# Gated attention kernel: squares of the keys moved from ScalarE to GpSimd and VectorE, half of the transposed tiles copied by VectorE, one SyncE store moved forward

## The chip, the cores and the metric

The kernel runs on one NeuronCore of a Trainium2 chip. The metric is the device time of one execution in microseconds (us), from three runs. TensorE is called PE here, VectorE DVE, ScalarE ACT, GpSimd POOL, SyncE SP.

## The reference, cut to what matters

The program is a stack of eight blocks on x of shape (4, 512, 512). Only one stage is touched. It does the third attention block (16 heads of 128, keys and values from a context of 512 tokens) and, interleaved with it, the state recurrence of the fourth one, whose inputs were made earlier.

```python
def _L2_xattn_ref(hidden_states, encoder_hidden_states, Wq, Wk, Wv, Wo, gq, gk):
    q = (hidden_states @ Wq).reshape(B, Sq, H, D)            # H = 16, D = 128
    k = (encoder_hidden_states @ Wk).reshape(B, Skv, H, D)
    v = (encoder_hidden_states @ Wv).reshape(B, Skv, H, D)
    q = rmsnorm(q, gq)        # x * rsqrt(mean(square(x), -1) + eps) * g
    k = rmsnorm(k, gk)
    scores = jnp.einsum('bqhd,bkhd->bhqk', q, k) * scale
    attn = jax.nn.softmax(scores, axis=-1)
    out = jnp.einsum('bhqk,bkhd->bqhd', attn, v)
    return out.reshape(B, Sq, H * D) @ Wo

# of the fourth block, the recurrence, per channel and for 16 states:
state = state * exp(d * A) + (d * u) * b ;  y = sum over states of state * c
```

## The kernel before

The stage is `l2_xattn`. It runs 16 units u = 0 to 15: four batches by four groups of four heads. Every engine has one instruction stream in which the work of unit u (scores, softmax, values, output) is mixed by hand with the preparation of unit u + 1 (keys, queries, values: written `(u + 1, ...)`) and with 16 steps n of the recurrence. There is no dynamic order: an instruction that waits holds up all that stands behind it on its engine.

**PSUM.** `l2_jobs` (L1693) lists every PSUM result as a job with the engine that empties it. The job with index k goes to bank k mod 7, and PE may write it only after the job seven places ahead of it in the list has been emptied (`Ring`). So the list has to stand in the order of PE's stream, and each swap in it changes who waits for whom. Bank 7 collects the sum over states.

**Keys.** For the next unit PE makes four tiles of 128 tokens by 512 (`k{u}_{t}`). ACT squares each head of a tile with a running sum (L2002), copies the tile to `k_tok`, POOL makes the inverse norms (`key_norms`, L2231), ACT multiplies each head of each tile by its norm (L1993), and PE turns `k_tok` (`keys_turned`) at the end of the unit.

**Probabilities.** For each head h PE makes four score tiles `s{u}_{h}_{t}`; DVE takes the maxima (L2090) and the bias (L2097), ACT the exponentials (L1976), DVE the normalisation (L2103, L2106), PE turns them (`pt{u}_{h}_{n}`), ACT copies the four turned tiles to `probs_t` (for h = 3 DVE copies two of them; the copy helper is L212), and PE forms the values `pv{u}_{h}`.

**Recurrence.** A step s = 16 u + n needs `row_b(s)` and `row_c(s)`, each a DMA on SP's queue (L1799, L1805) into one of three buffers. POOL makes inflow(s) (L2263), which may start when scan(s - 3) is done; it works two steps ahead of its n, so that its step n = 3 makes the inflow of state 5. ACT makes decay(s) (L2033). DVE runs scan(s) (L2156) and gather(s), the product with row_c (L2165). POOL adds two states to one (`add_pair`, L2272), and PE adds the pair to bank 7 (`collect`, L1929). `collect(u, m)` needs the pair of states 2m and 2m + 1. When all eight pairs are in, DVE's `skip_term` (L2171) reads the bank in the next unit, between gather 2 and the maxima of head 1, and SP stores it (`store_y`, L1793).

**SP.** In unit u SP issues in each step n first what its `if` lines name and then row_b for state n + 2 and row_c for state n. Step 3 loads `wo`, step 5 stores y of the unit before, step 8 loads `dt`, `u_in` and `wk`.

Of the kernel before, what the change touches and what calls it, by code (L numbers as in the profile page):

```python
# [9 lines left out]
ALU = mybir.AluOpType  # L10
# [1683 lines left out]
def l2_jobs():  # L1694

    jobs = []
    for u in range(-1, NU):
        pre, on = u + 1 < NU, u >= 0

        def score(h):  # L1700
            return [(f"s{u}_{h}_{t}", "act") for t in range(ST)] if on else []

        def turn(h):
            return [(f"pt{u}_{h}_{n}", "dve" if h == 3 and n % 2 else "act") for n in range(ST)] if on else []

        def value(h):
            return [(f"pv{u}_{h}", "act")] if on else []

        def query(h):
            return [(f"q{u + 1}_{h}", "act")] if pre else []  # L1710

        jobs += score(0)
        if (u + 1) % G2 == 0 and pre:
            jobs += [(f"xt{(u + 1) // G2}_{c}", "act" if c % 2 else "dve") for c in range(DC)]
        jobs += [(f"k{u + 1}_{t}", "act") for t in range(ST)] if pre else []
        jobs += score(1) + query(0) + turn(0) + query(1) + value(0) + turn(1) + score(2) + value(1) + query(2)
        jobs += turn(2) + score(3) + query(3) + value(2)
        jobs += [(f"ssq{u + 1}", "dve")] if pre else []
        jobs += turn(3) + value(3)
        jobs += [(f"v{u + 1}_{t}", "act") for t in range(ST)] if pre else []  # L1720
        jobs += [(f"kt{u + 1}_{h}", "dve") for h in range(4)] if pre else []
        jobs += [(f"out{u}_{t}", "dve") for t in range(ST)] if on else []
    return jobs


def l2_xattn(nc, g, a):

    with Phase(nc, "l2x") as ph:
# [21 lines left out]
        y_bank = g["psum"][:, 7, :]  # L1750
        (gains_in, gain_done, ctx_in, wk_in, wv_in, wq_in, wo_in, k_squared, k_norm, k_scaled, q_ms, q_norm,
         pool_steps, max_ready, bias_ready, inv_ready, probs_ready) = [sem(n) for n in (
             "gains_in", "gain_done", "ctx_in", "wk_in", "wv_in", "wq_in", "wo_in", "k_squared", "k_norm",
             "k_scaled", "q_ms", "q_norm", "pool_steps", "max_ready", "bias_ready", "inv_ready", "probs_ready")]
# [18 lines left out]
        def _(sp):  # L1773
# [49 lines left out]
            for u in range(NU):  # L1823
                for n in range(NS):
# [6 lines left out]
                    if n == 3 and u >= 1:  # L1831
                        ring.wait_filled(sp, 0, f"out{u - 1}_{ST - 1}")
                        weight(wo, "l2_wo", u, wo_in, rows=True)
                    if n == 5 and u >= 1:
                        store_y(u - 1)
                    if n == 8 and u + 1 < NU:
                        load_dt(u + 1)
                        load_u(u + 1)
# [13 lines left out]
        def _(pe):  # L1852
# [62 lines left out]
            def keys_turned(u):  # L1915
                if u < NU:
                    pe.wait_ge(k_scaled, (u + 1) * ST * 4)
                    for h in range(4):
                        ring.wait_for(pe, 0, free=f"kt{u}_{h}")
                        ring.fill(transpose_group(pe, bank(f"kt{u}_{h}"), [k_tok[:, t, h * P:(h + 1) * P]  # L1920
                                                                           for t in range(ST)], g["ident"][:]))
# [10 lines left out]
            for u in range(-1, NU):  # L1932
# [16 lines left out]
                query(u + 1, 2)  # L1949
                collect(u, 2)  # L1950
                turn(u, 2)
                score(u, 3)
                query(u + 1, 3)
# [15 lines left out]
        def _(act):  # L1969
# [16 lines left out]

            def key_scale(u, t):
                if u < NU:
                    act.wait_ge(k_norm, u + 1)
                    ring.wait_for(act, 0, drained=[f"k{u}_{t}"])  # L1990
                    for h in range(4):
                        tile = k_tok[:, t, h * P:(h + 1) * P]
                        act.activation(tile, tile, ACT.Copy, scale=norms[:, u % 2, 3, h, t:t + 1]).then_inc(k_scaled, 1)  # L1993

            def context(u, n, out):
                if u < NU:
                    for t in range(ST):
                        ring.wait_filled(act, 0, f"{n}{u}_{t}")
                        if n == "k":
                            for h in range(4):  # L2000
                                cols = slice(h * P, (h + 1) * P)
                                act.activation(k_sq[:, t % 2, cols], bank(f"k{u}_{t}")[:, cols], ACT.Square,  # L2002
                                               accum_out=norms[:, u % 2, 2, h, t:t + 1]).then_inc(k_squared, 1)
                            act.wait_ge(k_squared, (u * ST + t + 1) * 4)
                        copy(act, "act", ring, f"{n}{u}_{t}", out[:, t, :], bank(f"{n}{u}_{t}"))
# [8 lines left out]
            def turn(u, h):  # L2014
                if u >= 0:
                    for n in (0, 2) if h == 3 else range(ST):
                        ring.wait_filled(act, 0, f"pt{u}_{h}_{n}")
# [18 lines left out]
            for u in range(-1, NU):  # L2036
# [13 lines left out]
                value(u, 0)  # L2050
                key_scale(u + 1, 0)
                decays(u, 6)
# [4 lines left out]
                value(u, 1)  # L2057
                key_scale(u + 1, 1)
                query(u + 1, 2)
                decays(u, 9)  # L2060
                turn(u, 2)
                exponent(u, 3)
                decays(u, 10)
                query(u + 1, 3)
                key_scale(u + 1, 2)
                decays(u, 11)
                value(u, 2)
                key_scale(u + 1, 3)
                decays(u, 12)
# [8 lines left out]
        def _(dve):  # L2078
# [36 lines left out]
            def x_turned(u):  # L2115
                if u % G2 == 0 and u < NU:
                    for c in (0, 2):
                        job = f"xt{u // G2}_{c}"
                        ring.wait_filled(dve, 0, job)
                        copy(dve, "dve", ring, job, xt[:, c, :], bank(job))  # L2120

            def query_norms(u):
# [51 lines left out]
            for u in range(-1, NU):  # L2174
# [14 lines left out]
                gather(u, 3)  # L2189
                scan(u, 4)  # L2190
                normalise(u, 1)
                gather(u, 4)
                scan(u, 5)
                gather(u, 5)
                scan(u, 6)
                gather(u, 6)
                scan(u, 7)
                gather(u, 7)
# [5 lines left out]
                scan(u, 9)  # L2204
                gather(u, 9)
                maxima(u, 3)
                biases(u, 3)
                scan(u, 10)
                normalise(u, 3)
                gather(u, 10)  # L2210
                scan(u, 11)
                gather(u, 11)
                query_norms(u + 1)
                turn(u, 3)
                scan(u, 12)
                gather(u, 12)
# [12 lines left out]
        @blk.gpsimd  # L2229
        def _(pool):  # L2230
            def key_norms(u):  # L2231
                if u < NU:
                    n = norms[:, u % 2]
                    pool.wait_ge(k_squared, (u + 1) * ST * 4)
                    pool.tensor_tensor(n[:, 3], n[:, 2], g["inv_p"][:].rearrange("p (h t) -> p h t", h=4), ALU.mult
# [38 lines left out]
            for u in range(-1, NU):  # L2274
                for n in range(NS):
                    inflows(u, n)
                    add_pair(u, n - 1)
                    if n == 3:
                        key_norms(u + 1)
                    if n == 13 and u % G2 == 1:  # L2280
# [945 lines left out]
```

## Time and profile before

| | us |
|---|---|
| median of 3 runs | 3854.49 |
| lowest, highest run | 3843.07, 3872.61 |
| the profiled execution | 3872.61 |
| its span, first to last instruction | 3870.9 |
| mean granted clock of TensorE | 0.923 of full speed |
| busy over the span: PE, DVE, ACT, POOL | 3388.3, 2614.0, 1758.4, 1110.6 |

The touched stage runs from about 1537 to 3030 us of the span. The profile gives times from the start of the span. A matmul of two f32 operands shows as two instructions, so a score tile is two rows and `x8` is a group of four tiles.

### The profile page before, as it was taken

How to read it: one execution, taken by the hardware profiler on the slowest of the kernel's cores; microseconds unless marked ns; L12 is line 12 of the kernel's file. 1: busy time of each engine (PE TensorE's matmuls, PEld its weight loads, DVE VectorE, ACT ScalarE, POOL GpSimd, SP SyncE). 2: the span in 40 equal slices, each digit the busy share in tenths (PEclk: the TensorE clock that was granted, in tenths of full speed). 3: DMA queues.
4: the chain of work that ended last, by engine and by line, in shares of the span. 5: the costliest groups of instructions: out<-in, count | busy, mean ns of one | idle time of the engine just before them, and what ended most of it. 6: DMA issues, size and time to landing. Idle time of an engine off the chain costs nothing. (4 is left out here: it accounts for less than half of the span.)

```text
span 3870.9 us, 42977 instructions
## 1 busy us (share of the span) xinstructions
PE 3388.3 (88%) x14533; PEld 1966.7 (51%) x14564; DVE 2614.0 (68%) x3658; ACT 1758.4 (45%) x3362; POOL 1110.6 (29%) x814
## 2 busy tenths in 40 slices
PE   5858888999987877999999999999998799999526
PEld 2337644333335554555555555555554588877423
DVE  5844688777748886567767777777777432256578
ACT  4643243656644444655555555555554112155310
POOL 0120177000000000445444545545544224312100
PEclk9978899799999999999999999999998789999758
DMA  3023544222228001444444444444433513367511
GB/s 98 34 109 131 195 113 117 60 57 55 61 82 120 1 1 42 139 133 130 142 132 126 151 136 133 135 138 153 135 128 106 139 30 101 101 214 247 181 54 44
DMA packets 237232, 426.23 MB, mean 110 GB/s; under 512 B 40015, under 2 KB 73423, under 8 KB 229600
## 3 DMA queue, kind: packets, MB, share of 16 engines
q1 hardware_dynamic: 230784, 406.79, 35.0%
q0 software_dynamic: 6240, 16.81, 1.1%
q8 instruction: 114, 1.87, 0.2%
q14 instruction: 94, 0.77, 0.1%
HBM read 345.58 MB, written 81.59 MB: 110 GB/s over the span
## 5 line engine op out<-in xcount | busy, mean ns | idle before, releaser
L2263 POOL TENSOR_TENSOR l2x_inflow<-l2x_dtu,l2x_rows_b 128x512 f32<-128x512 f32 x256 | 409.5, 1600 | 591.8 <-DVE l2x_state L2156 555.9
L179 POOL TENSOR_TENSOR ln_work<-ln_work,minus_half 128x4 f32<-128x4 f32 x33 | 33.4, 1012 | 1353.9 <-DVE ln_work L167 1353.8
L2156 DVE TENSOR_TENSOR_SCAN l2x_state<-l2x_decay,l2x_inflow 128x512 f32<-128x512 f32 x256 | 399.5, 1561 | 18.2 <-ACT l2x_decay L2033 18.2
L1222 DVE TENSOR_REDUCE l1x_mx<-psum 128x2 f32<-128x1024 f32 x256 | 308.3, 1219 | 112.9 <-PE psum L1064 111.3
L1976 ACT ACTIVATE l2x_probs<-psum,l2x_soft,l2x_norms 128x512 f32<-128x512 f32 x256 | 195.8, 774 | 335.1 <-DVE l2x_soft L2097 335.1
L1179 ACT ACTIVATE l1x_split<-psum 128x1024 f32<-128x1024 f32 x256 | 262.1, 1025 | 171.2 <-PE psum L1064 171.1
L126 PE MATMUL psum<-l2x_probs_t,l2x_v_tok 128*128 128x512 f32 x512 | 235.2, 602 | 12.0 <-ACT l2x_probs_t L212 11.0
L126 PE MATMUL psum<-l2x_xt,l2x_wq 128*128 128x512 f32 x512 | 230.1, 593 | 0.6 <-issue 0.2
L126 PE MATMUL psum<-l2x_kt,l2x_qt 128*128 128x512 f32 x512 | 230.2, 592 | 0.0
L126 PE MATMUL psum<-l2x_wo,l2x_ot 128*128 128x512 f32 x512 | 225.1, 592 | 0.8 <-ACT l2x_ot L212 0.8
L2033 ACT ACTIVATE l2x_decay<-l2x_dt,a_neg 128x512 f32<-128x512 f32 x256 | 180.3, 717 | 76.7 <-DVE l2x_state L2156 76.7
L2165 DVE TENSOR_TENSOR l2x_state<-l2x_state,l2x_rows_c 128x512 f32<-128x512 f32 x256 | 201.8, 788 | 6.5
L2272 POOL TENSOR_TENSOR l2x_state<-l2x_state 128x512 f32<-128x512 f32 x128 | 192.2, 1501 | 10.2 <-DVE l2x_state L2165 10.2
L218 DVE SCALAR_TENSOR_TENSOR x_res<-psum,gate,x_res 128x512 f32<-128x512 f32 (+1 forms) x144 | 105.8, 747 | 116.7 <-PE psum L126 94.6
L2090 DVE TENSOR_REDUCE l2x_soft<-psum 128x1 f32<-128x512 f32 x256 | 163.6, 681 | 30.8 <-PE psum L126 30.8
L1088 PE MATMUL psum<-l1x_split,l1x_v 128*32 128x256 f32 x2048 | 173.5, 412 | 2.4 <-ACT l1x_o_sb L212 1.3
L126 PEld LDWEIGHTS psum<-l2x_probs_t,l2x_v_tok 128*128 128x128 f32 x512 | 98.3, 195 | 145.3 <-issue 122.0
L126 PE MATMUL psum<-l2f_xt,l2w_w_hi 128*128 128x512 f32 x512 | 162.2, 398 | 0.0
L126 PEld LDWEIGHTS psum<-l2x_xt,l2x_wq 128*128 128x128 f32 x512 | 96.1, 190 | 116.8 <-issue 116.2
L126 PEld LDWEIGHTS psum<-l2x_wo,l2x_ot 128*128 128x128 f32 x512 | 96.0, 190 | 116.4 <-issue 116.4
L2106 DVE TENSOR_SCALAR l2x_probs<-l2x_probs,l2x_soft 128x512 f32<-128x512 f32 x256 | 153.3, 660 | 2.3
L126 PEld LDWEIGHTS psum<-l2x_kt,l2x_qt 128*128 128x128 f32 x512 | 96.0, 190 | 114.3 <-issue 96.4
(392 smaller groups left out, 7440.1 us busy)
## 6 DMA issues: line engine op xcount, KB each, us to landing
l2x_rows_b<-l3x_xd_dram SPq DMA_DIRECT2D x256, 256.0 KB, 3.8
l2x_rows_c<-l3x_xd_dram SPq DMA_DIRECT2D x256, 256.0 KB, 3.3
l1x_heads_dram<-l1x_stage SPq DMA_DIRECT2D x32, 512.0 KB, 3.3
l2x_wq<-l_wq SPq DMA_DIRECT2D x16, 1024.0 KB, 8.2
l2x_wo<-l_wo SPq DMA_DIRECT2D x16, 1024.0 KB, 5.3
l2f_xs_dram<-l1f_empty SPq DMA_DIRECT2D x1, 11799.0 KB, 88.6
l2r_xs<-l2f_xs_dram SPq DMA_DIRECT2D x23, 513.0 KB, 3.8
l2r_raw<-l_w SPq DMA_DIRECT2D x11, 1024.0 KB, 7.0
```

The costliest lines, as they stand in the source:

```text
L126: last = pe.matmul(out, lhsT, rhs, start=(k == 0), stop=(k == len(pairs) - 1))
L1088: last = pe.matmul(bank(f"o{gg}", outr)[32 * j:32 * j + 32, cols], v[:, gg // NG, kt, h * VW:h * VW + 2 * HD], probs[:, kt % 2, j, cols], ...
L1179: main.drain(act.activation(probs[:, kt % 2, 2 * j:2 * j + 2, :], g["psum"][:, b:b + 2, :], ACT.Exp, scale=HD ** -0.5), f"{job}_0", banks=2)
L1222: main.drain(dve.tensor_reduce(mx[:, gg % 2, :, j, t], g["psum"][:, b:b + 2, :], AX.X, ALU.max), f"m{n}_0", banks=2)
L1976: ring.drain(act.activation(probs[:, h % 2, t, :], bank(f"s{u}_{h}_{t}"), ACT.Exp, bias=soft[:, h % 2, 1, t:t + 1], scale=norms[:, u % 2, ...
L2033: act.activation(decay[:, s % 3, :], dt[:, u % 2, :], ACT.Exp, scale=g["a_neg"][:, u % G2, n:n + 1]).then_inc(decay_ready, 1)
L2090: dve.tensor_reduce(soft[:, h % 2, 0, t:t + 1], bank(f"s{u}_{h}_{t}"), AX.X, ALU.max, negate=True).then_inc(max_ready, 1)
L2106: dve.tensor_scalar(probs[:, h % 2, t, :], probs[:, h % 2, t, :], soft[:, h % 2, 3, t:t + 1], None, ALU.mult).then_inc(probs_ready, 1)
L2156: dve.tensor_tensor_scan(state[:, s % KEPT, :], decay[:, s % 3, :], inflow[:, s % 3, :], 0.0, ALU.mult, ALU.add).then_inc(scan_done, 1)
L2165: dve.tensor_tensor(tile, tile, rows_c[:, s % 3, :], ALU.mult).then_inc(gathered, 1)
L2263: pool.tensor_tensor(inflow[:, s % 3, :], dtu[:], rows_b[:, s % 3, :], ALU.mult).then_inc(inflow_ready, 1)
L2272: pool.tensor_tensor(even, even, state[:, s % KEPT, :], ALU.add).then_inc(paired, 1)
```

## The change

- `key_squares` (new, on POOL at step n = 3 of the unit, before the norms, which move from step 3 to step 5) multiplies each key tile by itself into one of two buffers, after ACT has copied all four tiles.
- `key_sums` (new, on DVE between gather 5 and scan 6) reduces each tile of squares to four sums. The third square waits for the first sum and the fourth for the second, since there are two buffers.
- `key_scale` moves from ACT to DVE: one multiplication of 128 x 512 per tile, two tiles ahead of `query_norms` and two behind `turn(u, 3)`, in place of four ACT instructions of 128 x 128 per tile.
- `turn`: DVE copies the turned tiles 1 and 3 of every head, ACT 0 and 2.
- `score(u, 3)` stands before `turn(u, 2)` on PE and in the job list. On ACT `turn(u, 2)` moves behind `exponent(u, 3)` and step 10 of the decays. On DVE gather 9 moves behind the maxima of head 3.
- SP stores y at step 3, before row_b and row_c of that step, where it was step 5, and loads `dt` and `u_in` at step 6, where it was 8.

```diff
@@ l2_jobs
-            return [(f"pt{u}_{h}_{n}", "dve" if h == 3 and n % 2 else "act") for n in range(ST)] if on else []
+            return [(f"pt{u}_{h}_{n}", "dve" if n % 2 else "act") for n in range(ST)] if on else []
-        jobs += turn(2) + score(3) + query(3) + value(2)
+        jobs += score(3) + turn(2) + query(3) + value(2)
@@ sync
                         weight(wo, "l2_wo", u, wo_in, rows=True)
-                    if n == 5 and u >= 1:
                         store_y(u - 1)
-                    if n == 8 and u + 1 < NU:
+                    if n == 6 and u + 1 < NU:
                         load_dt(u + 1)
                         load_u(u + 1)
@@ tensor
-                    pe.wait_ge(k_scaled, (u + 1) * ST * 4)
+                    pe.wait_ge(k_scaled, (u + 1) * ST)
                 collect(u, 2)
+                score(u, 3)
                 turn(u, 2)
-                score(u, 3)
@@ scalar
-            def key_scale(u, t):
-                if u < NU:
-                    act.wait_ge(k_norm, u + 1)
-                    ring.wait_for(act, 0, drained=[f"k{u}_{t}"])
-                    for h in range(4):
-                        tile = k_tok[:, t, h * P:(h + 1) * P]
-                        act.activation(tile, tile, ACT.Copy, scale=norms[:, u % 2, 3, h, t:t + 1]).then_inc(k_scaled, 1)
-                        if n == "k":
-                            for h in range(4):
-                                cols = slice(h * P, (h + 1) * P)
-                                act.activation(k_sq[:, t % 2, cols], bank(f"k{u}_{t}")[:, cols], ACT.Square,
-                                               accum_out=norms[:, u % 2, 2, h, t:t + 1]).then_inc(k_squared, 1)
-                            act.wait_ge(k_squared, (u * ST + t + 1) * 4)
-                    for n in (0, 2) if h == 3 else range(ST):
+                    for n in (0, 2):
@@ vector
+            def key_sums(u):
+                if u < NU:
+                    for t in range(ST):
+                        dve.wait_ge(k_squared, u * ST + t + 1)
+                        dve.tensor_reduce(norms[:, u % 2, 2, :, t], k_sq[:, t % 2].rearrange("p (h d) -> p h d", h=4),
+                                          AX.X, ALU.add).then_inc(k_sum, 1)
+
+            def key_scale(u, tiles):
+                if u < NU:
+                    dve.wait_ge(k_norm, u + 1)
+                    for t in tiles:
+                        view = k_tok[:, t, :].rearrange("p (h d) -> p h d", h=4)
+                        dve.tensor_tensor(view, view, norms[:, u % 2, 3, :, t:t + 1].to_broadcast([P, 4, P]),
+                                          ALU.mult).then_inc(k_scaled, 1)
                 scan(u, 4)
+                turn(u, 0)
                 normalise(u, 1)
                 gather(u, 4)
                 scan(u, 5)
                 gather(u, 5)
+                key_sums(u + 1)
                 scan(u, 6)
                 gather(u, 6)
+                turn(u, 1)
                 scan(u, 7)
                 scan(u, 9)
-                gather(u, 9)
                 maxima(u, 3)
                 biases(u, 3)
+                gather(u, 9)
+                turn(u, 2)
                 gather(u, 11)
+                key_scale(u + 1, (0, 1))
                 query_norms(u + 1)
                 turn(u, 3)
+                key_scale(u + 1, (2, 3))
@@ gpsimd
+            def key_squares(u):
+                if u < NU:
+                    ring.wait_for(pool, 0, drained=[f"k{u}_{ST - 1}"])
+                    for t in range(ST):
+                        since(pool, k_sum, u * ST + t - 1)
+                        pool.tensor_tensor(k_sq[:, t % 2, :], k_tok[:, t, :], k_tok[:, t, :],
+                                           ALU.mult).then_inc(k_squared, 1)
                     inflows(u, n)
                     add_pair(u, n - 1)
                     if n == 3:
+                        key_squares(u + 1)
+                    if n == 5:
                         key_norms(u + 1)
```

## Rows read from the trace of the kernel before

**Rows 1.** Busy time by window: window, its length, busy PE, PEld, DVE, ACT, POOL, clock, DMA
```profile
1590.00:2960.00 1370.00, 1358.24 (x4357) 711.23 (x4355) 1006.89 (x1324) 747.94 (x1945) 682.04 (x439) 0.98 0.43 135
2960.00:3030.00 70.00, 53.59 (x160) 26.63 (x160) 55.48 (x71) 25.37 (x53) 29.36 (x18) 0.90 0.26 81
1890.00:1980.00 90.00, 89.98 (x290) 47.18 (x289) 64.39 (x85) 49.81 (x130) 45.51 (x31) 0.98 0.45 138
```
**Rows 2.** Timeline of PE, one unit: start us, us, what, [idle before <-releaser]
```profile
2401.46 3.60 PE L126 MATMUL psum<-l2x_kt,l2x_qt 128*128 128x512 f32 x8
...
2426.38 3.60 PE L126 MATMUL psum<-l2x_probs_t,l2x_v_tok 128*128 128x512 f32 x8
2429.82 1.91 PE L119 MATMUL psum<-ident,l2x_probs 128*128 128x128 f32 x16
2431.56 1.02 PE L1929 MATMUL psum<-l2x_state,ident 128*128 128x512 f32 x2
...
2445.33 3.60 PE L126 MATMUL psum<-l2x_kt,l2x_qt 128*128 128x512 f32 x8
```
**Rows 3.** Timeline of SP's queue in the same unit
```profile
2416.12 0.32 SPq L1793 DMA_DIRECT2D l3x_y_dram<-l2x_u_in  x1
2416.48 0.43 SPq L1799 DMA_DIRECT2D l2x_rows_b<-l3x_xd_dram  x1
2416.96 1.63 SPq L1805 DMA_DIRECT2D l2x_rows_c<-l3x_xd_dram  x1
```
**Rows 4.** Landing of the row_b issued at 2416.48, then of the row_c at 2416.96
```profile
DMA to landing us min/median/max: 4.0/4.0/4.0
...
DMA to landing us min/median/max: 4.6/4.6/4.6
```
**Rows 5.** Timeline of DVE in the same unit
```profile
2415.36 0.73 DVE L2171 SCALAR_TENSOR_TENSOR l2x_u_in<-l2x_u_in,skip,psum 128x512 f32<-128x512 f32 x1
...
2418.63 1.23 DVE L2156 TENSOR_TENSOR_SCAN l2x_state<-l2x_decay,l2x_inflow 128x512 f32<-128x512 f32 x1
2419.89 0.69 DVE L2165 TENSOR_TENSOR l2x_state<-l2x_state,l2x_rows_c 128x512 f32<-128x512 f32 x1
2420.50 2.30 DVE L2156 TENSOR_TENSOR_SCAN l2x_state<-l2x_decay,l2x_inflow 128x512 f32<-128x512 f32 x1
...
2449.69 0.16 DVE L2097 TENSOR_TENSOR l2x_soft<-l2x_soft,l2x_norms 128x4 f32<-128x4 f32 x1
...
2453.28 1.67 DVE L2106 TENSOR_SCALAR l2x_probs<-l2x_probs,l2x_soft 128x512 f32<-128x512 f32 x4
...
2460.63 0.17 DVE L2125 TENSOR_SCALAR l2x_norms<-psum 128x16 f32<-128x16 f32 x1 [3.21 <-PE psum L1911]
...
2476.90 2.73 DVE L2133 TENSOR_SCALAR l2x_kt<-psum,l2x_gains 128x512 f32<-128x512 f32 x4 [7.27 <-PE psum L119]
```
**Rows 6.** Timeline of POOL in the same unit
```profile
2412.10 1.26 POOL L2263 TENSOR_TENSOR l2x_inflow<-l2x_dtu,l2x_rows_b 128x512 f32<-128x512 f32 x1 [1.16 <-DVE l2x_state L2156]
...
2421.68 2.19 POOL L2272 TENSOR_TENSOR l2x_state<-l2x_state 128x512 f32<-128x512 f32 x1
```
**Rows 7.** Timeline of ACT: first exponential of head 3
```profile
2449.89 0.78 ACT L1976 ACTIVATE l2x_probs<-psum,l2x_soft,l2x_norms 128x512 f32<-128x512 f32 x1 [2.61 <-DVE l2x_soft L2097]
```
**Rows 8.** Groups by line and shape, stage or span: xcount | busy, mean ns | idle
```profile
L1993 ACT ACTIVATE l2x_k_tok<-l2x_k_tok,l2x_norms 128x128 f32<-128x128 f32 x240 | 76.1, 393 | 0.0
L1632 DVE TENSOR_REDUCE l1f_ys<-l1f_z 128x1 f32<-128x2048 f32 x16 | 36.6, 2286 | 0.5
L212 DVE COPY l2x_probs_t<-psum 128x512 f32<-128x512 f32 x32 | 22.0, 691 | 34.0 <-PE psum L119 34.0
```
**Rows 9.** Timeline of PE: waits inside the stage and in its last unit
```profile
2520.03 3.70 PE L126 MATMUL psum<-l2x_probs_t,l2x_v_tok 128*128 128x512 f32 x8 [1.33 <-ACT l2x_probs_t L212]
...
2964.72 2.05 PE L1929 MATMUL psum<-l2x_state,ident 128*128 128x512 f32 x2 [6.11 <-DVE l2x_u_in L2171]
...
2973.57 6.03 PE L126 MATMUL psum<-l2x_probs_t,l2x_v_tok 128*128 128x512 f32 x8 [4.36 <-ACT l2x_probs_t L212]
```
**Rows 10.** Busy time by window behind the later of those waits, clock near the end
```profile
2973.50:2978.00 4.50, 4.43 (x5) 1.85 (x6) 4.47 (x7) 0.63 (x2) 1.61 (x2) 0.50 0.26 74
```

More of the change, by code:

```diff
@@ L1750, in l2_xattn @@
         y_bank = g["psum"][:, 7, :]
-        (gains_in, gain_done, ctx_in, wk_in, wv_in, wq_in, wo_in, k_squared, k_norm, k_scaled, q_ms, q_norm,
+        (gains_in, gain_done, ctx_in, wk_in, wv_in, wq_in, wo_in, k_squared, k_sum, k_norm, k_scaled, q_ms, q_norm,
          pool_steps, max_ready, bias_ready, inv_ready, probs_ready) = [sem(n) for n in (
-             "gains_in", "gain_done", "ctx_in", "wk_in", "wv_in", "wq_in", "wo_in", "k_squared", "k_norm",
+             "gains_in", "gain_done", "ctx_in", "wk_in", "wv_in", "wq_in", "wo_in", "k_squared", "k_sum", "k_norm",
              "k_scaled", "q_ms", "q_norm", "pool_steps", "max_ready", "bias_ready", "inv_ready", "probs_ready")]
@@ L2050, in _ @@
                 value(u, 0)
-                key_scale(u + 1, 0)
                 decays(u, 6)
@@ L2057, in _ @@
                 value(u, 1)
-                key_scale(u + 1, 1)
                 query(u + 1, 2)
                 decays(u, 9)
-                turn(u, 2)
                 exponent(u, 3)
                 decays(u, 10)
+                turn(u, 2)
                 query(u + 1, 3)
-                key_scale(u + 1, 2)
                 decays(u, 11)
                 value(u, 2)
-                key_scale(u + 1, 3)
                 decays(u, 12)
@@ L2204, in _ @@
                 scan(u, 9)
-                gather(u, 9)
                 maxima(u, 3)
                 biases(u, 3)
+                gather(u, 9)
+                turn(u, 2)
                 scan(u, 10)
@@ L2233, in key_norms @@
                     n = norms[:, u % 2]
-                    pool.wait_ge(k_squared, (u + 1) * ST * 4)
+                    pool.wait_ge(k_sum, (u + 1) * ST)
                     pool.tensor_tensor(n[:, 3], n[:, 2], g["inv_p"][:].rearrange("p (h t) -> p h t", h=4), ALU.mult
```

## The prediction

> **What bounds the kernel now.** I read the busy time by window first. Over 1370 us of the touched stage PE is busy for 1358.2, so it idles 11.8 us; DVE is busy for 1006.9, ACT for 747.9 and POOL for 682.0 [rows 1]. PE sets the time, and a unit takes some 91 us. Then the timeline of PE, to find where it waits: in the unit read here not once [rows 2]. Elsewhere it waits 1.33 us for ACT's copies of turned tiles in five units, all but the first being those that also turn x, one such wait standing in the rows, and 6.11 and 4.36 us in the last unit [rows 9]. So no relief of ACT or DVE can give more than these waits and the clock that they cost, while anything that makes PE wait is paid in full. The reader should keep the places where PE needs something that was ready long before, because there a delay is free until the slack is used up. The one that matters is collect(u, 1) on PE at 2431.56 [rows 2], which needs POOL's second add_pair. That ran from 2421.68 for 2.19 us [rows 6], to 2423.9: a slack of 7.7 us.
>
> **Times below** are those of one unit (PE's scores start at 2401.46 [rows 2]); the other units repeat it.
>
> **ACT's relief.** ACT loses 16 scalings per unit (76.1 us over 15 units, 5.1 each [rows 8]), as many squares and six copies. ACT is no bound, so this gives time only where PE waits for ACT: the five waits of 1.33 us, 6.7 us in all. I cost it at that or less, as the next wait may swallow it.
>
> **The store on SP.** The old order had row_b and row_c of step 3 on their way before the store's wait. Now they stand behind it. The store needs skip_term, which starts at 2415.36 and takes 0.73 us [rows 5]; it is issued at 2416.12, and the row_b and row_c behind it go out at 2416.48 and 2416.96 [rows 3]. In the old kernel these were those of step 5; in the new one they are those of step 3. They land 4.0 and 4.6 us later [rows 4]: row_b(5) at 2420.5, row_c(3) at 2421.6. POOL's inflow 5 began at 2412.10 [rows 6]; now it cannot before 2420.5. DVE's gather 3 began at 2419.89 [rows 5]; now 2421.6. Queued behind inflow 5 on POOL are the squares, inflow 6 and the pair.
>
> **The squares and sums.** POOL: inflow 5 to 2421.8 (1.26 [rows 6]), first and second square to some 2424.8. The third waits for DVE's first sum. DVE: gather 3 ends at 2422.2; scan 4 beside a working POOL takes 2.1 (the rows have 1.23 alone and 2.30 beside POOL [rows 5]), to 2424.3; two copies of turned tiles at 0.65 (the row has 0.69 as a mean of one, overlapping [rows 8]) to 2425.6; normalise 1.8 (1.67 for its four passes alone [rows 5]) to 2427.4; gather 4, scan 5, gather 5 some 2.45 to 2429.85. A sum over 512 columns I take at 0.65: a reduction of 2048 columns takes 2.29 [rows 8], a quarter of that is 0.57, and start-up is added. First sum to 2430.5. Then on POOL, each at 1.26: third square 2431.8, fourth 2433.05 (the second sum is done by then), inflow 6 2434.3, pair 2435.6, or 2436.5 if the pair meets DVE's scan 6 and takes the 2.19 of [rows 6]. I take 2436.1. PE's collect(u, 1) moves from 2431.56 to 2436.1: 4.5 us of wait per unit. Behind it on PE stand the scores of head 2, and so everything.
>
> Bounds for this term: without the late rows and without interference the chain begins at 2427.9 and ends at 2434.1, 2.5 us; with each of its four POOL operations 0.6 longer it is some 7 us. By the Trainium skill (SBUF — State Buffer, "Who interferes with whom") a DVE instruction with one SBUF input, a reduction among them, does not contend with GpSimd, so the third and fourth square would run at 1.26 beside the sums; no row here shows such a pair. By that rule the term stays at 4.5; with both at the 2.19 of the slow row [rows 6] it would be 6.4.
>
> It comes in 11 units of this kind. Unit 0 has no store: chain end at 2434.4, 2.9 less the 1.3 gained, 1.5 us. In the three units that also turn x PE is some 7 us later against DVE; the chain, paced there by PE's turned tiles, ends 1.2 us past the old time of collect(u, 1). Together 11 x 4.5 + 1.5 + 3 x 1.2 = 54.6.
>
> **Scores of head 3 before turn 2.** In the new job list the last of head 2's turned tiles takes the bank of the first score tile of head 3, and query 3 that of the second. With S for the start of those scores (2445.33 [rows 2]): the bias comes at S + 4.36 [rows 5], the first exponential at S + 4.56 for 0.78 us [rows 7], so the bank is free at S + 5.35. PE wants it at S + 3.43 + 3 x 0.44 = S + 4.75. It waits 0.6, and then 0.35 for the second exponential, together 0.95. In the old list these banks belonged to copies done long before. Times 15: 14 us. Lower bound nothing, upper 2 us each if DVE comes late to the maxima.
>
> **The clock.** After the wait of 4.36 us in the last unit eight matmuls took 6.03 us [rows 9] where they take 3.60 [rows 2], the granted clock being 0.50 in that stretch [rows 10], the lower level of 1.2 GHz. The 4.5 us waits are as long, so I add 2.0 for each of the 11: 22 us. Bounds: nothing, and 2.4 in all 15, 36 us.
>
> **Costs hidden.** DVE gets four sums, four scalings and six copies: 2.6 + some 4 (bounds 0.69 and 1.58 each, from products alone and beside POOL) + 3.9, some 10.5 us on 64.4 in 90 [rows 1]. The first two scalings stand ahead of a 3.21 us idle, the others ahead of a 7.27 us idle [rows 5]; both cover them. Without this cover keys_turned would be late by 3 us. POOL gets 5 us on 45.5 [rows 1]. `dt` and `u_in` at step 6 are waited for by nobody near. The norms at step 5 are needed only by the scalings 20 us later. Preparation of unit 0 has long waits for weights; nothing. In the last unit, DVE's added copies and ACT's saved ones leave about +1.
>
> **Sum.** 54.6 + 14 + 22 + 1, less 1.5 for small waits that are swallowed: 90 us. The profiled execution would go from 3872.6 to 3963. It was the slowest of three, 18 above the median, so I set the sum on the median: 3854.5 + 90 = 3945.
>
> **Rivals.**
> A, no change: the chain ends before 2431.56 after all and the bank waits vanish. Its place is the POOL pair; it would have to begin 4.5 us earlier. For it speaks the 7.7 us of slack, against it the program order on SP and POOL. Time: 3854.5 less the 1.33 us waits, some 3848. This is also the case that the change does not do what it says.
> B, faster: PE loses the waits of the last unit (10.5 us) and the 6.7 us, and the clock loss behind each, some 4 more: 3833, still within 1%. To pass 1% (38.5 us) the clock dips of all units would have to go too, for which no part of the change works. It decides if the second pair is in time and the swap costs nothing.
> C, the waits without clock loss: 3854.5 + 68 = 3923; with the late rows harmless too (2.9 in the 11 units) 3905. For it: the row of 1.33 us shows no slow matmuls behind a short wait.
> D, worse interference: the chain 7 us long in the 11 units and the clock down in all 15: 3854.5 + 77 + 5 + 14 + 36 = 3987. For it: DVE's scan at 2.30 and POOL's pair at 2.19 when they meet.
>
> **How the numbers follow.** Forecast 0.45, C 0.25, D 0.15, A 0.12, B 0.03 (of it 0.02 past 1%). The range from 3895 to 3990 holds the forecast, C and D; A and B are left out, with the edges. A measurement of this kernel can hardly tell less than 1% from no change. Faster by over 1%: 0.02; within 1%: 0.15 (A, the rest of B, the lowest edge of C); slower: 0.83.
>
> **What would show it.** In the new trace: PE waiting 4 to 5 us before collect (L1929) of the second pair in 11 units, with POOL as releaser; POOL's third square beginning right behind DVE's first sum; inflow 5 released by the row_b transfer; gather 3 by row_c; PE waiting under 1 us for L1976 at the fourth turned tile of head 2; a granted clock of 0.5 behind the wait. ACT's busy time should fall by some 12 us per unit with no gain from it. If PE waits nowhere in front of L1929, the forecast is wrong at its main step; if the store is not ahead of row_b(5) in time, or that row is not late, the term falls to 2.9.

## The result: 2.9% slower, and the profile after

The changed kernel takes 3974.61 us (median of 4 runs) beside 3860.68 for the kernel before, a ratio of 1.029 with a 95% interval of 1.0236 to 1.0346, or some 114 us. The forecast was 3945, its range 3895 to 3990. The forecast was set on a median of 3854.49 for the kernel before; a fourth run of it (3866.86) moves that median to 3860.68. The profiled execution has a span of 3960.9 us, 90 us more than the one before; but it reached the stage 18 us earlier, the stages ahead of it being unchanged, so the stage itself is the better measure. From the first matmul of the query norms to the last `collect` it took 1571.6 us, where it took 1467.2: 104 us more. The timeline of PE gives the ends, first before, then after:

```profile
1560.87 6.19 PE L1911 MATMUL psum<-ones,l2x_q_sq 128*128 128x1 f32 x32 [1.32 <-ACT l2x_qt L212]
...
3026.15 1.88 PE L1929 MATMUL psum<-l2x_state,ident 128*128 128x512 f32 x4
```

```profile
1542.60 6.09 PE L1910 MATMUL psum<-ones,l2x_q_sq 128*128 128x1 f32 x32 [1.31 <-ACT l2x_qt L212]
...
3112.29 1.88 PE L1928 MATMUL psum<-l2x_state,ident 128*128 128x512 f32 x4
```

Busy time by window after (columns as in [rows 1]: length, PE, PEld, DVE, ACT, POOL, clock, DMA):

```profile
1600.00:3040.00 1440.00, 1361.10 (x4270) 700.06 (x4269) 1140.27 (x1496) 556.22 (x1112) 726.08 (x485) 0.96 0.38 126
```

PE now idles 78.9 us of 1440, beside 11.8 of 1370. ACT's busy share fell from 55% (747.9 of 1370) to 39% (556.2 of 1440) and nothing came of it. The granted clock is 0.96 where it was 0.98. What that costs can be read from PE's busy time between the two ends given above: the profile has 4608 matmul instructions there in both kernels, and they keep PE busy for 1441.0 us before and 1473.7 after, 32.7 more. The rest of the 104 us is idle time of PE: 26.2 us before, 97.9 after, 71.7 more.

How far can the length of the stage in a single execution be trusted? The profiled execution of the kernel before was the slowest of its four. In two of the runs below that cost nothing measurable, scale_only and act_order, the stage took 1460.1 and 1461.4 us. So such a length is good to some 7 us.

The waits of PE after, from the list of who waited for whom between 1590 and 3110 us (total us, times, longest):

```profile
PE psum L1928 <- POOL l2x_state L2282: 40.9, 15, 3.9
PE psum L119 <- ACT l2x_probs L1975: 34.4, 16, 3.1
PE psum L126 <- DVE l2x_probs_t L212: 9.4, 4, 5.7
PE psum L1928 <- DVE l2x_u_in L2167: 5.1, 1, 5.1
```

The first is the second `collect` waiting for POOL's pair, in all 15 units. The second is the fourth turned tile of head 2 waiting for the bank of the first score tile of head 3, in all 16 units: 31.3 us in the first 15, 3.1 in the last. Unit 5 is of the same kind as unit 9, the one of [rows 2], and lies some 350 us earlier on the span. PE (start us, us, what, [idle <-releaser]):

```profile
2080.05 1.91 PE L119 MATMUL psum<-ident,l2x_probs 128*128 128x128 f32 x16
2084.99 1.13 PE L1928 MATMUL psum<-l2x_state,ident 128*128 128x512 f32 x2 [3.03 <-POOL l2x_state L2282]
2085.95 5.29 PE L126 MATMUL psum<-l2x_kt,l2x_qt 128*128 128x512 f32 x8
...
2102.24 1.47 PE L119 MATMUL psum<-ident,l2x_probs 128*128 128x128 f32 x12
2105.52 0.66 PE L119 MATMUL psum<-ident,l2x_probs 128*128 128x128 f32 x4 [1.80 <-ACT l2x_probs L1975]
2106.32 5.37 PE L126 MATMUL psum<-l2x_xt,l2x_wq 128*128 128x512 f32 x8
```

Behind the two waits of this unit eight matmuls take 5.29 and 5.37 us where they take 3.60 [rows 2]. POOL and DVE in the same unit:

```profile
2070.56 1.27 POOL L2273 TENSOR_TENSOR l2x_inflow<-l2x_dtu,l2x_rows_b 128x512 f32<-128x512 f32 x1 [9.38 <-DMA l2x_rows_b<-l3x_xd_dram]
2071.78 3.40 POOL L2238 TENSOR_TENSOR l2x_k_sq<-l2x_k_tok 128x512 f32<-128x512 f32 x2
2080.46 2.04 POOL L2238 TENSOR_TENSOR l2x_k_sq<-l2x_k_tok 128x512 f32<-128x512 f32 x2 [5.28 <-DVE l2x_norms L2107]
2082.46 1.26 POOL L2273 TENSOR_TENSOR l2x_inflow<-l2x_dtu,l2x_rows_b 128x512 f32<-128x512 f32 x1
2083.68 1.26 POOL L2282 TENSOR_TENSOR l2x_state<-l2x_state 128x512 f32<-128x512 f32 x1
```

```profile
2071.20 1.18 DVE L2161 TENSOR_TENSOR l2x_state<-l2x_state,l2x_rows_c 128x512 f32<-128x512 f32 x1 [1.80 <-DMA l2x_rows_c<-l3x_xd_dram]
2072.30 2.06 DVE L2152 TENSOR_TENSOR_SCAN l2x_state<-l2x_decay,l2x_inflow 128x512 f32<-128x512 f32 x1
2074.28 1.26 DVE L212 COPY l2x_probs_t<-psum 128x512 f32<-128x512 f32 x2
...
2079.09 0.69 DVE L2161 TENSOR_TENSOR l2x_state<-l2x_state,l2x_rows_c 128x512 f32<-128x512 f32 x1
2079.70 1.27 DVE L2107 TENSOR_REDUCE l2x_norms<-l2x_k_sq 128x4 f32<-128x512 f32 x2
2081.54 0.69 DVE L2107 TENSOR_REDUCE l2x_norms<-l2x_k_sq 128x4 f32<-128x512 f32 x1 [0.56 <-POOL l2x_k_sq L2238]
2082.53 0.69 DVE L2107 TENSOR_REDUCE l2x_norms<-l2x_k_sq 128x4 f32<-128x512 f32 x1 [0.31 <-POOL l2x_k_sq L2238]
2083.81 2.21 DVE L2152 TENSOR_TENSOR_SCAN l2x_state<-l2x_decay,l2x_inflow 128x512 f32<-128x512 f32 x1 [0.59 <-POOL l2x_inflow L2273]
...
2088.75 1.21 DVE L2152 TENSOR_TENSOR_SCAN l2x_state<-l2x_decay,l2x_inflow 128x512 f32<-128x512 f32 x1
2090.00 0.69 DVE L2161 TENSOR_TENSOR l2x_state<-l2x_state,l2x_rows_c 128x512 f32<-128x512 f32 x1
...
2096.90 3.96 DVE L2087 TENSOR_SCALAR l2x_probs<-l2x_probs,l2x_soft 128x512 f32<-128x512 f32 x4
```

This is the chain as forecast, link by link: row_b late, row_c late by 1.80, the third square behind the first sum, inflow 6, the pair, PE. But read on past it: the normalisation of head 2 takes 3.96 us, where it takes 1.67 when POOL is still; it takes 3.5 to 4.0 in 15 of the 16 units. POOL is then working off what the squares held up. That is a second effect of the squares, further down the same DVE queue, and the forecast did not have it. The run late_norms, below, tests what it is worth.

### The profile page after: what moved, and what is told of

The parts are those of the page before. It is cut to its first block and busy times, and to the rows that moved or that the text cites. A ratio compares the mean times of both kernels' runs of the same rounds, so it can differ in the third digit from the quotient of the medians.

```text
span 3960.9 us, 42400 instructions
## 1 busy us (share of the span) xinstructions
PE 3403.5 (86%) x14533; PEld 1962.3 (50%) x14564; DVE 2783.5 (70%) x3882; ACT 1569.4 (40%) x2498; POOL 1176.4 (30%) x878
## 5 line engine op out<-in xcount | busy, mean ns | idle before, releaser
L2152 DVE TENSOR_TENSOR_SCAN l2x_state<-l2x_decay,l2x_inflow 128x512 f32<-128x512 f32 x256 | 377.1, 1473 | 27.1 <-ACT l2x_decay L2018 18.1
L126 PE MATMUL psum<-l2x_xt,l2x_wq 128*128 128x512 f32 x512 | 247.8, 631 | 1.6 <-issue 0.6
L126 PE MATMUL psum<-l2x_kt,l2x_qt 128*128 128x512 f32 x512 | 245.0, 624 | 0.0
L2161 DVE TENSOR_TENSOR l2x_state<-l2x_state,l2x_rows_c 128x512 f32<-128x512 f32 x256 | 223.7, 874 | 24.2 <-DMA l2x_rows_c<-l3x_xd_dram 18.7
L2282 POOL TENSOR_TENSOR l2x_state<-l2x_state 128x512 f32<-128x512 f32 x128 | 175.0, 1367 | 41.4 <-DVE l2x_state L2161 41.4
L1928 PE MATMUL psum<-l2x_state,ident 128*128 128x512 f32 x256 | 143.6, 646 | 46.0 <-POOL l2x_state L2282 40.9
L119 PE MATMUL psum<-ident,l2x_probs 128*128 128x128 f32 x1024 | 142.6, 295 | 36.5 <-ACT l2x_probs L1975 35.1
L1088 PE MATMUL psum<-l1x_split,l1x_v 128*32 128x256 f32 x2048 | 164.2, 393 | 2.4 <-ACT l1x_o_sb L212 1.3
L119 PEld LDWEIGHTS psum<-ident,l2x_probs 128*128 128x128 f32 x1024 | 128.3, 154 | 69.0 <-ACT l2x_probs L1975 39.5
```

The costliest lines, as they stand in the source:

```text
L119: last = pe.transpose(bank[:, k * P:(k + 1) * P], tile, ident)
L126: last = pe.matmul(out, lhsT, rhs, start=(k == 0), stop=(k == len(pairs) - 1))
L1088: last = pe.matmul(bank(f"o{gg}", outr)[32 * j:32 * j + 32, cols], v[:, gg // NG, kt, h * VW:h * VW + 2 * HD], probs[:, kt % 2, j, cols], ...
L2152: dve.tensor_tensor_scan(state[:, s % KEPT, :], decay[:, s % 3, :], inflow[:, s % 3, :], 0.0, ALU.mult, ALU.add).then_inc(scan_done, 1)
L2161: dve.tensor_tensor(tile, tile, rows_c[:, s % 3, :], ALU.mult).then_inc(gathered, 1)
L2282: pool.tensor_tensor(even, even, state[:, s % KEPT, :], ALU.add).then_inc(paired, 1)
```

## The experiments

Each run was compared with the kernel before on the same chip. The ratios below are to that kernel; the changed kernel stands at 1.029. The diffs are cut to the lines that show the edit. An expectation speaks of a theory and a rival: the first is the explanation under test, the second the other reading of the same rows.

**undo_store.** SP's part undone.

```diff
                         weight(wo, "l2_wo", u, wo_in, rows=True)
+                    if n == 5 and u >= 1:
                         store_y(u - 1)
-                    if n == 6 and u + 1 < NU:
+                    if n == 8 and u + 1 < NU:
```

> The changed kernel with SP's store and loads back at steps 5 and 8. Theory (the late row_b and row_c of step 3 lengthen the chain to the second pair): inflow 5 starts again where scan 2 ends, gather 3 no longer waits its 1.8 us for row_c, and PE's wait before the second collect falls by about 1.7 us in the 14 units with a store, from 2.8 to some 1.1 on average (unit 0, which has no store, waits 1.66 in the changed kernel). With the clock that is some 30 us below the changed kernel: about 3945. Rival (only the two square buffers make the chain, the rows are in time anyway): same as the changed kernel, 3974.

Measured 3959.55, ratio 1.0284 (1.0263 to 1.0305): not distinguishable from the changed kernel. The theory wanted some 24 us less waiting before the collects and 30 us less time. The waits went nearly so far, the time did not. Waits of PE in this run:

```profile
PE psum L119 <- ACT l2x_probs L1976: 54.9, 20, 3.1
PE psum L1929 <- POOL l2x_state L2283: 22.9, 15, 1.7
```

18.0 us went from the collects (40.9 to 22.9), and 20.5 came at the bank of head 3 (34.4 to 54.9).

**undo_swap.** Turn 2 ahead of the scores of head 3 again, in the job list, on PE, on ACT and on DVE.

```diff
-        jobs += score(3) + turn(2) + query(3) + value(2)
+        jobs += turn(2) + score(3) + query(3) + value(2)
```

> The changed kernel with turn 2 ahead of the scores of head 3 again, on PE, in the job list, on ACT and on DVE. Theory (the last turned tile waits for the bank of the first score tile, 15 waits of 0.6 to 3.1 us, 31 us in all): these waits vanish, the waits before the second collect stay at 2.7 each; with the clock behind them some 40 us less: about 3935. Rival (a wait removed here comes back as a wait for the turned tiles or at the next unit's collect): less than 10 us gained.

Measured 3973.51, ratio 1.0308 (1.0288 to 1.0327): the rival was right, even with nothing gained. The waits at the bank are gone, and PE met the same lateness in front of turn 2:

```profile
PE psum L119 <- DVE l2x_probs L2087: 44.7, 17, 3.8
PE psum L1928 <- POOL l2x_state L2282: 41.4, 15, 3.9
```

**split.** Third and fourth square one step later on POOL.

```diff
                     if n == 3:
-                        key_squares(u + 1)
+                        key_squares(u + 1, (0, 1))
+                    if n == 4:
+                        key_squares(u + 1, (2, 3))
```

> The changed kernel, but POOL makes the third and fourth square one step later, behind inflow 6 and the second pair. Same work, same buffers. Theory (the pair stands behind the squares that wait for DVE's sums): PE no longer waits before the second collect; the next thing late is DVE's copies of turn 1, which stand behind the sums, with a wait of about 1 us before value 1. Idle from 41 to some 15 us, with the clock about 35 us less: 3938. Rival (POOL and DVE simply have too much work between them here, wherever it stands): the same waits at other places, 3974.

Measured 3949.86, ratio 1.0249 (1.023 to 1.0267), perhaps 0.4% better than the changed kernel, with intervals that meet. The 41 us of waits for the pair are gone, so the place of the squares ahead of inflow 6 and the pair was their cause. But the theory expected 35 us from that and the rival nothing, and the rival was nearer, since 34 us of waiting returned further on, 10 at the bank and 24 at DVE's copies:

```profile
PE psum L119 <- ACT l2x_probs L1975: 44.7, 16, 3.1
PE psum L126 <- DVE l2x_probs_t L212: 33.1, 18, 4.9
```

**undo_squares.** Squares with their running sums on ACT, norms at step 3; no `key_squares`, no `key_sums`.

```diff
+                        if n == "k":
+                            for h in range(4):
+                                act.activation(..., ACT.Square, accum_out=...)
-                key_sums(u + 1)
-                        key_squares(u + 1)
-                    if n == 5:
                         key_norms(u + 1)
```

> The changed kernel with the squares and their sums on ACT again, as before, and the norms on POOL at step 3; the scaling stays on DVE, the store, the swap and the copies stay as changed. Theory (squares and sums are the largest part): no wait before the second collect, and the normalisation of head 2 runs without POOL's backlog beside it, so the waits behind the swap fall from 1.8 to 3.1 to about 1 us each. Some 75 us below the changed kernel: about 3898. Rival (DVE's load as a whole, copies and scaling included, makes it late): at most 35 us gained, about 3940, with waits for DVE's copies.

Measured 3881.37, ratio 1.0073 (1.0054 to 1.0091). Three quarters of the loss go with the squares and their sums, more than the theory wanted (3898). But the waits behind the swap were 33.1 us in this run, as large as in the changed kernel, though the normalisation of head 2 takes 1.67 or 1.68 in all 16 units; that half of the expectation failed. So neither the sums nor POOL's backlog is needed to make DVE late at the maxima of head 3. The stage shows what did go: of its 104.4 us 71.5 are gone, 44.6 of them idle time, about the 40.9 of the waits for the pair, the rest the clock.

**before_swap.** The swap alone on the kernel before, on all four engines' streams.

```diff
-        jobs += turn(2) + score(3) + query(3) + value(2)
+        jobs += score(3) + turn(2) + query(3) + value(2)
```

> The kernel before with only the swap: scores of head 3 ahead of turn 2 on PE and in the job list, ACT's turn 2 behind its exponentials of head 3 and step 10, DVE's gather 9 behind the maxima of head 3. Theory (the bank of the first score tile of head 3 is wanted some 0.6 us before it can be free even when DVE is in time): waits of about 1 us in each of 16 units, 0.4% slower, 3866. Rival (the waits of 1.8 to 3.1 us in the changed kernel come wholly from DVE's lateness): no difference, 3851.

Measured 3868.77, ratio 1.0039 (1.0019 to 1.006). That is 15 us, with an interval from 7 to 23. PE waits once a unit behind the swap, for 0.57 us in each of the first 15 units and 2.50 in the last; the line is one of the 15:

```profile
2067.43 0.66 PE L119 MATMUL psum<-ident,l2x_probs 128*128 128x128 f32 x4 [0.57 <-ACT l2x_probs L1976]
```

**late_norms.** POOL's norms at step 9.

```diff
-                    if n == 5:
+                    if n == 9:
                         key_norms(u + 1)
```

> The changed kernel with POOL's norms of the keys at step 9 in place of 5; nobody needs them before DVE's scaling behind gather 11. Theory (POOL, held up by the squares, works off its backlog while DVE normalises head 2, and the two get in each other's way: four passes take 3.96 us where they take 1.67 alone): the backlog is gone some 4 us earlier, the normalisation takes about 2 us, the waits behind the swap fall by 1 to 2 us each, 25 us less with the clock, 3949. Rival (DVE's own queue makes it late): the same as changed, 3974.

Measured 3958.23, ratio 1.0247 (1.0202 to 1.0292). The normalisation of head 2 in the same unit, DVE:

```profile
2099.91 1.67 DVE L2087 TENSOR_SCALAR l2x_probs<-l2x_probs,l2x_soft 128x512 f32<-128x512 f32 x4
```

It is 1.67 in place of 3.96, and 1.67 or 1.68 in all 16 units, so POOL's backlog did make it long. But the whole fell by no more than the intervals leave open, and the stage took 1572.2 us, as in the changed kernel. The rows of the same unit, ahead of that normalisation, show why:

```profile
2089.97 2.30 DVE L2152 TENSOR_TENSOR_SCAN l2x_state<-l2x_decay,l2x_inflow 128x512 f32<-128x512 f32 x1
2092.30 1.58 DVE L2161 TENSOR_TENSOR l2x_state<-l2x_state,l2x_rows_c 128x512 f32<-128x512 f32 x1
```

This scan and gather (of step 7) took 1.21 and 0.69 in the changed kernel, where POOL made its norms beside them. Now POOL makes the pair and inflows there. Together they are 1.98 us longer, and the normalisation is 2.29 us shorter. So most of what one instruction of DVE gained, two others lost; the wait behind the swap fell by 0.49 us in this unit, from 1.80 to 1.31.

**squares_swap_undo.** Squares on ACT and the swap undone; the store, the copies and the scaling as changed.

```diff
-        jobs += score(3) + turn(2) + query(3) + value(2)
+        jobs += turn(2) + score(3) + query(3) + value(2)
-                key_sums(u + 1)
-                        key_squares(u + 1)
```

> The run that put the squares and sums back on ACT, now with the swap undone as well. Store, copies and DVE's scaling stay as changed. Theory (with DVE on time the swap costs of itself; its 33 us of waits in that run vanish): about 3850, no slower than the kernel before. Rival (as in the run that undid the swap alone, the wait comes back in front of turn 2): about 3880.

Measured 3898.2, ratio 1.0105 (1.006 to 1.015). The rival was nearer: the waits came back in front of turn 2, 37.0 us in 18 waits. With the squares gone something else still made DVE late.

**before_store.** SP's part alone on the kernel before.

```diff
-                    if n == 5 and u >= 1:
                         store_y(u - 1)
-                    if n == 8 and u + 1 < NU:
+                    if n == 6 and u + 1 < NU:
```

> The kernel before with only SP's part: store of y at step 3, loads at step 6. Theory (row_b and row_c of step 3 are late by 8 and 1.7 us, but without the squares on POOL the second pair is still ready before 2427 of the unit read, 4 us before PE wants it): no difference, 3851. Rival (the late inflow alone delays DVE's softmax): 10 to 20 us slower.

Measured 3861.65, ratio 1.0028 (1.0007 to 1.0049): a loss of some 11 us (3 to 19), at the lower edge of the rival's 10 to 20, where the theory had none. DVE waited 19.3 us in 12 waits for row_c, and PE waited 17.3 us in 12 waits for DVE's normalisations, where it waits 5.3 us in 5 in the kernel before. This one is for head 2:

```profile
2061.40 1.97 PE L119 MATMUL psum<-ident,l2x_probs 128*128 128x128 f32 x16 [0.96 <-DVE l2x_probs L2105]
```

**copies_scale.** The kernel before with DVE's copies and DVE's scaling.

```diff
-            ... "dve" if h == 3 and n % 2 else "act" ...
+            ... "dve" if n % 2 else "act" ...
+                turn(u, 0)
+                turn(u, 1)
+                turn(u, 2)
+                key_scale(u + 1, (0, 1))
+                key_scale(u + 1, (2, 3))
```

> The kernel before with two parts of the change: DVE copies tiles 1 and 3 of every head, and DVE scales the keys. Squares and sums on ACT, swap and store as before. Theory (DVE's queue is late at the maxima of head 2 by what is put in ahead of them: 2.6 us of copies and, where the store is moved, 1.8 us of waiting for row_c; without the store the rest is near the slack): waits in front of turn 2 fall from 2.4 to about 0.6 us a unit, 3862. Rival (copies alone carry it): as the run without squares and swap, 3898.

Measured 3854.64, ratio 1.0001 (0.9979 to 1.0022). Nothing can be measured, where the theory expected some 10 us. PE waits 11.2 us in 9 waits for DVE's normalisations. This and squares_swap_undo differ only in SP's part: 1.0001 against 1.0105. SP's part costs 0.3% on the kernel before and 1% on this one, in which DVE has the copies and the scaling on top. That the copies do it, by using up DVE's slack ahead of the maxima of head 2, is the likelier reading, as they stand there and the scaling does not; no run has SP's part with the copies alone.

**squares_scale.** The kernel before with the squares on POOL and the sums and scaling on DVE; no copies, no swap, no store.

```diff
+                key_sums(u + 1)
+                key_scale(u + 1, (0, 1))
+                key_scale(u + 1, (2, 3))
+                        key_squares(u + 1)
+                    if n == 5:
                         key_norms(u + 1)
```

> The kernel before with the squares on POOL, the sums and the scaling on DVE; copies, swap and store as before. Theory (the chain to the second pair begins where gather 5 ends; without the two copies and the late row_c that is some 3 us earlier than in the changed kernel, so the wait before the second collect falls from 2.7 to near 0 or 1 us; the sums, 3.5 us with their waits, and POOL's backlog then make DVE late at the normalisation of head 2, with 2 to 3 us in front of turn 2): about 3900, most of the change's loss. Rival (the chain's wait is the loss): under 3865.

Measured 3975.19, ratio 1.0312 (1.0278 to 1.0346). This is the whole loss, with three parts of the change left out, and much more than the 3900 expected. There is not one wait for the pair any more; PE meets most of it at turn 2, with 72.8 us of waits for DVE's normalisations, and 18.0 us more at ACT's copies. Timeline of PE, then of DVE:

```profile
2107.70 1.02 PE L1929 MATMUL psum<-l2x_state,ident 128*128 128x512 f32 x2
2113.07 3.39 PE L119 MATMUL psum<-ident,l2x_probs 128*128 128x128 f32 x16 [4.34 <-DVE l2x_probs L2088]
```

```profile
2091.12 1.27 DVE L2108 TENSOR_REDUCE l2x_norms<-l2x_k_sq 128x4 f32<-128x512 f32 x2
...
2095.23 2.24 DVE L2153 TENSOR_TENSOR_SCAN l2x_state<-l2x_decay,l2x_inflow 128x512 f32<-128x512 f32 x1 [0.59 <-POOL l2x_inflow L2271]
...
2108.52 4.49 DVE L2088 TENSOR_SCALAR l2x_probs<-l2x_probs,l2x_soft 128x512 f32<-128x512 f32 x4
```

From the first sum to scan 6 DVE loses 4.1 us. Scans beside a busy POOL take up to 2.24 us in place of 1.22 and gathers 1.58 in place of 0.69, and the normalisation takes 4.49 where 1.67 is possible.

**scale_only.** The kernel before with only the scaling on DVE.

```diff
-                key_scale(u + 1, 0)
...
+                key_scale(u + 1, (0, 1))
+                key_scale(u + 1, (2, 3))
```

> The kernel before with only the scaling moved to DVE (two tiles ahead of query_norms, two behind turn 3, norms at step 3 as before). Both theories and the forecast: hidden under DVE's idle time, 3850, within 0.2% of the kernel before. Rival (its two SBUF inputs collide with POOL, 3.4 us for two tiles where 1.3 is the time alone, and this makes scans 12 and 13 or the turning of the keys late): 5 to 15 us slower.

Measured 3851.57, ratio 1.0004 (0.9984 to 1.0024): hidden, as forecast.

**act_order.** The kernel before with one order changed on ACT.

```diff
                 exponent(u, 1)
-                decays(u, 3)
                 query(u + 1, 0)
-                decays(u, 4)
                 turn(u, 0)
+                decays(u, 3)
+                decays(u, 4)
```

> The kernel before with ACT's decays of steps 3 and 4 behind its copies of turn 0 in place of ahead of them. In five units PE waits 1.33 us for those copies, in the last unit 4.36. Each decay takes 0.6 us of ACT's queue; the scans need them 5 us later. Theory (what PE waits for is paid in full, so also won in full): the waits fall to about 0.1 and 3.1, 7 to 8 us faster, 0.2%. Rival (the wait comes back further on in the unit): no difference.

Measured 3856.24, ratio 1.0012 (0.9994 to 1.003): no gain, as the rival had it. The waits of 1.33 us are gone, and waits for DVE's normalisations stand in their place (10.9 us in 9 waits, where the kernel before has 5.3 in 5), such as

```profile
1787.29 1.97 PE L119 MATMUL psum<-ident,l2x_probs 128*128 128x128 f32 x16 [1.25 <-DVE l2x_probs L2106]
```

No version tried is faster than the kernel before.

## Why the prediction held, and where its steps missed

**PE is the bound and pays every wait.** Held. The direction and the place, squares on POOL and sums on DVE, were right: squares, sums and scaling without the other parts give 1.0312, the scaling alone 1.0004. What share is due to the sums in DVE's queue and what to POOL's products beside DVE's work is not shown: no run has the one without the other. One reading of the rows was wrong, without weight in the sum: the waits of 1.33 us stand in units 0, 2, 6, 10 and 14, and x is turned in units 3, 7 and 11.

**The chain to the second pair.** The mechanism held in every link, the size was too large: 4.5 us was forecast for the unit read, 3.03 measured in its like. Counted from the start of PE's turn 1 (2429.82 [rows 2], 2080.05 here) gather 5 was forecast to end at +0.03, and the first sum began at -0.35. The third and fourth square together took 2.04 us and not 2.5, and the pair ran at 1.26 and not halfway to 2.19. By the Trainium skill (SBUF — State Buffer, "Who interferes with whom") a reduction and GpSimd do not contend; here the trace agrees: DVE's sums take 0.69 beside the squares. Over 15 units the term was forecast at 54.6 and measured 40.9: in the 11 units put at 4.5 the waits are 1.7 to 3.9, with a mean of 3.1, while unit 0 (1.5 forecast, 1.66 measured) and the three that turn x (1.2 forecast, 1.6 to 2.1 measured) came near.

**The late rows.** Held as an event: inflow 5 waited 9.38 us for row_b, gather 3 waited 1.80 for row_c. As a price it failed: undoing it takes 18 us from the collects and gives nothing measurable back, since DVE is late further on anyway.

**The swap.** Forecast 0.95 a unit, 14 us. Alone it makes PE wait 0.57 a unit: the wait for the bank is as derived (0.6), the second wait, for query 3, does not occur. In the changed kernel the wait was 0.6 to 3.1, with a mean of 2.1, 31.3 us over the 15 units, beyond even the bound of "upper 2 us if DVE comes late to the maxima". The step that failed is that the 14 us in the sum took DVE to be in time, and it comes late in nearly every unit. The squares are not what it takes: without them and the sums the waits at the bank were still 33.1 us (undo_squares), with the swap undone too 37.0 in front of turn 2 (squares_swap_undo), and only without SP's part 11.2 (copies_scale). So SP's store together with DVE's copies and scaling, all put at nothing for this wait, is enough.

**The clock.** Forecast 22 us for the collects, none for the swap; measured 32.7 for the whole stage. Held in kind: most waits of 1.8 us and more are followed by slow matmuls, which rival C denied.

**Adding the terms.** As a count of one trace the sum is sound: the waits of the changed kernel and its clock do add up to the 104 us. What does not hold is that each wait is a price of its own, set by its own place, as the prediction priced the wait at the pair and the wait at the bank. The places are not independent: every undoing of a place left the time within 0.5%, and the waits moved on, to the bank (undo_store), in front of turn 2 (undo_swap), to the bank and the copies (split). Nor are the causes. Squares, sums and scaling alone cost 3.1% (squares_scale), the other parts with the scaling 0.7% (undo_squares), and all together 2.9% and not 3.8. Undoing the squares and sums gave 2.2%. One reading fits all of this: DVE and POOL are late behind the squares, PE pays that at the first need it meets, and by having waited there it finds the later ones more nearly ready. By it the waits at the bank are no longer with the squares (34.4) than without (33.1), and grow when the pair is in time (split), as they do. It stays a reading; no run isolates it. What the forecast had too much at the pair (14 us) it had too little behind it (17 us at the bank, 11 of the clock). The two errors partly cancelled: that the sum of 90 came so near the 114 is in part luck, that it came from this chain is not.

**Costs put at nothing.** The scaling held. The copies held with the scaling (1.0001), but with SP's part added the three cost 1%, though SP's part alone costs 0.3% and the others nothing measurable. The prediction looked for DVE's slack only at the end of the unit, where it has idle time, and not in its middle, where it has none: in the unit of [rows 5] DVE does not idle once from 2409.94 to 2440.06.

Still open, besides the share of sums and squares: why undo_squares with the swap is faster (1.0073) than without it (1.0105, intervals that meet). It was not taken apart.

## What to carry to other kernels

When one late queue feeds a bound engine at several points, the waits at those points are not separate prices: a wait at one of them covers lateness at the next, and removing it can move it there. So price the lateness of the queue, and in an experiment undo its cause and not the place where it is met. A ping-pong between two in-order engines through two buffers costs both of them their place in the queue; where the second half waits, everything behind it waits too, and the backlog is then worked off beside work that it slows down. Idle time of an engine covers an added instruction only if it lies between that instruction and the next thing somebody waits for.

## What the runs showed of the hardware

A normalisation of four 128x512 passes on DVE takes 1.67 us beside an idle POOL and 3.96 (after) or 4.49 (squares_scale) beside POOL's products. The kernel before has it too: 3.46 us for head 1 in the unit of [rows 5]. Moving POOL's work away from it brought it back to 1.67 (late_norms), with no instruction of DVE changed, and lengthened others that now ran beside POOL.

The granted clock fell to its lower level behind waits as short as 1.80 us: eight matmuls behind such a wait took 5.37 us in place of 3.60. It did not fall behind every one: behind the wait of 1.33 us in [rows 9], eight took 3.70, and behind one of 2.44 us at 2381.69 of the changed kernel they took 3.60.

It also fell where PE did not wait at all. In the kernel before, the granted clock was at or near 0.50 just behind the 32 one-column matmuls of the query norms in 12 of 16 units, and reduced in three more; in the unit of [rows 2] sixteen 128x128 matmuls behind them took 3.65 us, where they take 1.91.
